# Value tiles in two steps with single maximum units between them

**Profile.** One profiled execution on the slowest core, in us unless ns is written; L12 is line 12 of the kernel. 1 busy time (PEld: TensorE's weight loads), 2 busy tenths in 40 slices (PEclk: granted clock), 3 DMA queues, 4 the chain that ended last, 5 costly groups with the idle time before them and its releaser, 6 DMA issues.

```text
span 660.3 us, 15335 instructions
## 1 busy us (share of the span) xinstructions
PE 581.6 (88%) x5429; PEld 402.7 (61%) x5429; DVE 339.3 (51%) x736; ACT 302.8 (46%) x578; POOL 175.9 (27%) x241
## 2 busy tenths in 40 slices
PE   3867999999999999999999999999998455499997
PEld 2654667567666766766676676667666324256665
DVE  3645663665565376556636655663661656322221
ACT  2412665555565555556555555655555121022222
POOL 2224322502332250233225023313540100400111
PEclk9966999999999999999999999999999575589999
DMA  9688637815863781586378158607820910268882
GB/s 226 137 238 220 136 109 201 216 29 191 210 145 99 199 211 37 187 213 147 99 197 220 31 183 214 149 0 198 214 52 1 267 53 0 77 226 288 293 294 80
DMA packets 67446, 103.77 MB, mean 157 GB/s; under 512 B 7616, under 2 KB 46257, under 8 KB 67424
## 3 DMA queue, kind: packets, MB, share of 16 engines
q1 hardware_dynamic: 53312, 88.79, 50.5%
q10 hardware_dynamic: 13296, 13.12, 6.7%
q0 software_dynamic: 816, 1.58, 0.7%
HBM read 77.86 MB, written 25.59 MB: 157 GB/s over the span
## 4 chain that ended last, share of the span: by engine, by line
PE 70%; DVE 10%; DMA 6%; issue 5%; ACT 3%; SPq 2%; POOL 2%; DVEq 0%; POOLq 0%; ACTq 0%
PE bank L1369 15%; PE bank L1324 9%; PE bank L1286 9%; PE bank L1353 9%; PE bank L1299 8%; PE bank L723 5%; PE bank L742 4%; PE bank L1302 3%; PE bank L1268 2%; DMA kst<-k_parts 2%; DVE cxT_part L1463 2%; DMA x_sb<-in_x 1%; DVE mx L1487 1%; POOL kp L1104 1%; DVE res L1474 1%
## 5 line engine op out<-in xcount | busy, mean ns | idle before, releaser
L1487 DVE TENSOR_REDUCE mx<-bank 128x1 f32<-128x512 f32 x192 | 126.6, 688 | 65.7 <-PE bank L1324 65.2
L1193 ACT ACTIVATE prob<-bank 128x512 f32<-128x512 f32 (+1 forms) x208 | 123.2, 594 | 61.8 <-PE bank L1353 61.1
L1369 PE MATMUL bank<-prob,vaug 128*34 128x128 f32 (+1 forms) x1664 | 123.3, 275 | 0.0
L1104 POOL TENSOR_TENSOR kp<-res,kp 128x512 bf16<-128x512 f32 x64 | 59.3, 926 | 177.1 <-DVE kp L1481 175.9
L1286 PE MATMUL bank<-cxT_part,wk_part 128*128 128x512 f32 (+1 forms) x384 | 93.9, 383 | 2.9 <-DVE res L1474 2.9
L1202 ACT ACTIVATE res<-bank 128x512 f32<-128x512 f32 (+1 forms) x104 | 61.2, 597 | 71.6 <-PE bank L1302 54.6
L1369 PEld LDWEIGHTS bank<-prob,vaug 128*34 128x34 f32 (+1 forms) x1664 | 84.8, 111 | 11.7 <-issue 0.7
L1353 PEld LDWEIGHTS bank<-qst,kst 99*128 99x128 bf16 (+1 forms) x1664 | 61.0, 100 | 47.4 <-issue 30.4
L1120 POOL TENSOR_TENSOR vaug<-res 128x256 f32<-128x256 f32 (+1 forms) x104 | 75.3, 734 | 54.2 <-ACT res L1202 54.2
L1299 PE MATMUL bank<-wkv_parts,cxT_part 128*128 128x512 f32 (+1 forms) x208 | 87.5, 445 | 2.0 <-DVE qtok L1543 2.0
L1474 DVE SCALAR_TENSOR_TENSOR res<-bank,bkc,kp 128x512 f32<-128x512 f32 x64 | 40.5, 633 | 92.1 <-ACT kp L1178 92.1
(11 more groups left out here) (183 smaller groups left out, 530.8 us busy)
## 6 DMA issues: line engine op xcount, KB each, us to landing
kst<-k_parts SPq DMA_DIRECT2D x192, 200.1 KB, 5.2
w_sb<-in_L_ffn_W SPq DMA_DIRECT2D x18, 1024.0 KB, 5.9
cx<-in_ctx ACTq DMA_DIRECT2D x24, 512.0 KB, 4.4
k_parts<-kp SPq DMA_DIRECT2D x48, 256.0 KB, 4.6
k_parts<-kp SPq DMA_DIRECT2D x48, 144.2 KB, 4.2
qst<-q_parts SPq DMA_DIRECT2D x6, 256.0 KB, 4.9
a_slots<-empty SPq DMA_DIRECT2D x1, 1419.0 KB, 12.3
x_slots<-empty SPq DMA_DIRECT2D x1, 1408.0 KB, 6.2
```

The lines of the kernel that those rows point to most:

```text
L1104: pool.tensor_tensor(kp[2][:, g, c * CH * P:c * CH * P + w], res[:, k % RR, 0:w], kp[1][:, g, c * CH * P:c * CH * P + w], ALU.subtract).th ...
L1193: act.activation(prob[0:rows_, n % RP, :], bkS[n % 2][0:rows_, :], ACT.Exp).then_inc(s_exp, 1)
L1369: mm = pe.matmul(bkO[r:r + 2 * VW, (jj // 2) * P:(jj // 2 + 1) * P], vaug[0:keys(t), t, 2 * jj:2 * jj + 2, :].rearrange("p h v -> p (h v)" ...
L1487: dve.tensor_reduce(mx[:, g * NPJ + j, c:c + 1], bkX[n % 2][:, :], AX.X, ALU.max).then_inc(s_mx, 1)
```

**Timings so far.**

- median of 3 runs: 663.28 us (661.97 to 663.65)
- the profiled execution: time, span: 662.42 us, 660.3 us
- TensorE busy (mean granted clock 0.937 of full): 581.6 us, 88%
- VectorE, ScalarE, GpSimd busy: 339.3, 302.8, 175.9 us
- share of the chain that ended last: TensorE, VectorE, DMA: 70%, 10%, 6%
- value matmuls of 512 columns, 208 of them: 87.5 us
- value matmuls of 256 columns, 208 of them: 59.2 us
- matmuls of the maximum units, 512 of them: 76.9 us

**Computes.**

```python
Qp = Q @ Wq + bq
Kp = K @ Wk + bk
Vp = Kp @ Wv + bv
...
scores = jnp.einsum('bhqd,bhkd->bhqk', Qh, Kh) / math.sqrt(dh)
attn = jax.nn.softmax(scores, axis=-1)
Oh = Qh + jnp.einsum('bhqk,bhkd->bhqd', attn, Vh)
```

**Patch.** A value tile becomes two units, "w" (k = 0) and "v" (k = 1, which raises the semaphore). The units b stand singly after a step, at three steps of four. The last b comes after w9 (before: after v7), p behind it, and m after v11 (before: after v10). The matmuls, their number and their shapes stay as they were. ScalarE, VectorE and GpSimd get the same work in the new order of the list.

```diff
-            order, w = [("v", 0), ("o", 0)], 0
+            order, w = [("w", 0), ("v", 0), ("o", 0)], 0
             for t in range(1, KT):
-                order.append(("v", t))
-                while w < min(UG, (UG * t + KT - 7) // (KT - 6)):
-                    order.append(("b", w))
-                    w += 1
-                if t == KT - 4:
-                    order.append(("p", 0))
-                if t == KT - 3:
+                for step, kind in ((2 * t, "w"), (2 * t + 1, "v")):
+                    order.append((kind, t))
+                    if w < min(UG, step * 3 // 4):
+                        order.append(("b", w))
+                        w += 1
+                        if w == UG:
+                            order.append(("p", 0))
+                if t == KT - 2:
                     order.append(("m", 0))
             return order
...
-                    elif kind == "v":
-                        if n >= 2:
-                            pe.wait_ge(s_vcp, i * NV + n - 1)
-                        elif n == 0:
-                            pe.wait_ge(s_res, i * NKP + NKP - 2)
-                        else:
-                            pe.wait_ge(s_ctxT[0], i * NC + NC)
-                        for k in range(KD):
-                            at = slice(n * P, n * P + keys(n))
-                            pe.matmul(bkV[n % 2][0:keys(n), :], cxT[0][:, k, at],
-                                      wkv2[:, k, :, :].rearrange("p a n -> p (a n)"),
-                                      start=(k == 0), stop=False, skip_group_check=True)
-                            mm = pe.matmul(bkV[n % 2][0:keys(n), 0:D], cxT[1][:, k, at], wkv2[:, k, 0, :],
-                                           start=False, stop=(k == KD - 1), skip_group_check=True)
-                        mm.then_inc(s_v, 1)
+                    elif kind in ("w", "v"):
+                        k = 1 if kind == "v" else 0
+                        if k == 0:
+                            if n >= 2:
+                                pe.wait_ge(s_vcp, i * NV + n - 1)
+                            elif n == 0:
+                                pe.wait_ge(s_res, i * NKP + NKP - 2)
+                            else:
+                                pe.wait_ge(s_ctxT[0], i * NC + NC)
+                        at = slice(n * P, n * P + keys(n))
+                        pe.matmul(bkV[n % 2][0:keys(n), :], cxT[0][:, k, at],
+                                  wkv2[:, k, :, :].rearrange("p a n -> p (a n)"),
+                                  start=(k == 0), stop=False, skip_group_check=True)
+                        mm = pe.matmul(bkV[n % 2][0:keys(n), 0:D], cxT[1][:, k, at], wkv2[:, k, 0, :],
+                                       start=False, stop=(k == KD - 1), skip_group_check=True)
+                        if k:
+                            mm.then_inc(s_v, 1)
```

More of the change, by code:

```diff
@@ L61, in perceiver_kernel @@
     NF = NS - 2
-    assert NF % 2 == 1
+    assert NF % 2 == 1 and KD == 2
     def width(c):
```

**Predicted.** The prediction took TensorE to set the pace in the value stage; 1.9 - 0.7 + 0.4 = 1.6 us a batch, 13 us over 8 batches, less a little slack, gave 675 us, 8 times in 10 between 665 and 681.

**After the run.** Change in run time: +3.3%.

The kernel takes 685.90 us (median of 4 runs, 684.73 to 686.61) against 663.29 us before: 22.6 us more, ratio 1.0333 with a 95% interval of 1.0306 to 1.0361. The profiled execution took 684.73 us, with a span of 682.5 us against 660.3.

The account below looks back on a forecast made before the run.

Parts of the forecast that it names:

- The round trips: Value stage: each turn from value tile to maximum unit and back loses 0.33 us; 6 more add about 1.9 us a batch.
- The saved waits: Value stage: single units save waits for maxima and one for ScalarE's copy, about 0.7 us a batch.
- The tail: End of the value stage, last b through m to first score unit: the shorter tail adds 0.4 us a batch.
- slack elsewhere: Outside the value stage's terms: slack takes up a little of the 13 us; no size given.
- 1.6 us a batch, 13 us over 8 batches: Value stages of all batches: 1.9 for trips, less 0.7 for saved waits, plus 0.4 for the tail.
- The way to the other side: Mid-tile b streams without the trip's loss: about 0.3 us a batch saved, near 660.5 us; faster by over 0.3% had 0.17.

**Why the prediction was wrong.**

The main cause, stated outright: TensorE loses 0.33 us each time that it goes from a value tile (weights over all 128 columns of the array) to a maximum unit (two matmuls with 64 columns of weights side by side) and back, and the change turns the 7 such round trips of each batch into 13. With each unit's two matmuls made one of full width in both halves of the heads, and the order of the changed kernel kept, the round trip costs 0.03 us and the kernel takes 666.44 us against 665.74 before, ratio 1.0000 (0.9976 to 1.0024). A part of that total may come from the second half's units, the 0.03 us does not. The trips have a second effect, in the first batch only: the engine, at half clock when it has waited for the keys, stays there for the whole value stage.

The forecast was 675 us, range 665 to 681. The time was 685.9: the direction held, the size did not.

**The round trips: right.** The prediction took 0.33 us for a trip, and held that a place in the middle of a tile would be no cheaper. The trace after shows 0.89 us for half a tile and one b at either place, where the half tile alone is 0.35 and b an estimated 0.21. Stages with 7, 10 and 13 trips and the same tail take 16.25, 17.05 and 17.57 us. Going from one matmul over the whole width of the array to two side by side reads as a change of mode, and so this agrees with the Trainium skill, "TensorEngine Tiling (Array Packing)", section "Key Properties": "Changing tiling mode (not just tile) drains the TensorE". The 0.33 and 0.03 us are the traces' numbers.

**The saved waits: nearly right.** Forecast 0.7 us a batch for VectorE's maxima and ScalarE's copy; with single units and the old tail the stage grew by 1.32 us where six trips cost 1.98, so by subtraction 0.66 were saved. The late wait for ScalarE's copy (0.31 us ahead of a load) is still there, between other tiles.

**The tail: too small.** The last maximum unit stands one and a half tiles later than before and the transposed maxima one tile nearer to the first score unit. Forecast 0.4 us a batch, with no price for the wait that this brings ahead of the first score unit. With the 13 trips kept and both moved back to where they were, within half a tile, the stage went from 18.20 to 17.57 us, so it is 0.63: 0.34 of it TensorE's wait for ScalarE's row, 0.29 the longer first score unit behind that wait. The sum for a steady batch was 1.6 us, the measured one 1.95. Over 8 batches that makes 15.6 us in place of 13. And no "slack elsewhere" took any of it up: the time from value stage to value stage grew from 57.9 to 59.85 us, by the whole 1.95.

**The step that failed: the sum "1.6 us a batch, 13 us over 8 batches" took the first batch for one like the rest.** It was worked out from rows at the full clock, 2.4 GHz. The first batch begins its maximum units after about 3 us of idle time on TensorE, at a granted clock of 0.50. Before, with pairs, it was back at full 5 us later; after, it stayed at 0.50 from 55 to 80 us. The stage grew by 8.8 us, 6.8 more than in a steady batch. This is what put the time outside the range; 675 and 6.8 for it, 2.6 for the larger steady loss and about 1.3 for a later start of the first value stage, which is not the change's, come to 685.7.

That the order of the first batch does it, and not chance, is shown in both directions. With the new order in the first batch alone, its value stage took 32.4 us and the kernel 8.9 us more than before; with the new order everywhere but there it took 21.9 us, against 21.7 before, with the full clock from 65 us on. All three traces of kernels with half-width single units from the start of that batch had the half clock until the last of them was over, 21 to 25 us after the first. The kernel before and the two others that came to pairs from the same wait had the full clock 4.7 to 5.1 us after their first pair, and so had the kernel with full-width single units, 4.8 us after its first unit. One of the two, with three pairs first and single units behind, took 22.9 us for the stage. So it is not the single units as such, nor the wait alone. That it is the time lost at the trips is the likely reading, but it was not separated from the half-width matmuls themselves. The Trainium skill, "TensorE: Matmul & The Clock Gate", section "What's actually happening", says that "the default state is throttled, and activity releases the throttle"; the traces here agree in the kernel before (0.50 when its first pair starts, full 5.1 us later), and add that the clock can stay at 0.50 although the rows show TensorE busy for all 5.00 us of each stretch from 60 to 80 us: the time lost at the trips stands inside those rows.

**The way to the other side.** The prediction's rival was a trip in mid-tile that costs nothing, because loads slip under running matmuls, and 660.5 us (its own 0.3 us a batch makes it 660.9). It did not happen with half-width units. It is what happens with full-width ones.

**What stays open.** Which part of the split, the side-by-side matmuls or their 64 columns of weights, makes the next load wait was not taken apart. Single stretches at half clock came up in other batches too, one in the kernel with the new order in the first batch alone and three in the one with full-width units: each stood behind a wait of TensorE for the keys' DMA of 0.8 to 1.6 us, but a wait of 0.76 us brought none, so what decides it is open. Such stretches are a likely reason why the kernel before ran from 663.3 to 671.6 us in the later measurements (mean granted clock 0.943 in its fastest run, 0.925 in its slowest), but that was not shown. Each stage above is read from one execution of its kernel.

**What to carry to other kernels.**

Before spreading small units evenly between large ones, look at the starts of the matmuls on both sides of a unit, and price the trip: where the units use the array at different widths, each change of width can cost time that no wait shows (0.33 us a round trip here), and grouping them was worth more here than an even mix. Sum a change's effect from rows at the clock at which each stage runs, and look by itself at the stretch behind every long wait of TensorE; there an order with more round trips can keep the engine at half clock, as it did here for 23 us after the first unit. Where an order moves the last unit of a chain towards its consumer, count the small steps of the other engines between them first.

**What the runs showed of the hardware.**

- A full-width matmul behind half-width ones (96x64 weights, two side by side) had its weights loaded, and started, 0.34 us after these had started, where their stream is an estimated 0.21 us; from it to its second matmul it took 0.34 us instead of 0.23. Behind one full-width matmul of the same type and length (96x128 weights) the load began at once, the matmul started after 0.04 us and its second followed 0.43 us later, so the whole trip took 0.30 us less.
- At 1.2 GHz (granted clock 0.50), value matmuls and half-width single units in turn left the granted clock at 0.50 for 25 us with TensorE's rows busy without a gap. In steady batches the same order ran at 1.00 throughout, so here it held a full clock that it did not bring back.
- VectorE's first cast of 128x4 elements took 0.17 us in the new place and 0.52 in the old one, while the last small step took 0.70 in both; GpSimd was at work beside the long ones, but beside short ones as well, so the cause is open.
